# Group norm and attention on one core: V's tiles in two halves of 256 output channels

### What is the reference?

```python
h = _group_norm(x, gn_w, gn_b)                       # 32 groups
qkv = jnp.einsum('bchw,oc->bohw', h, qkv_w) + qkv_b[None, :, None, None]
q, k, v = jnp.split(qkv, 3, axis=1)                  # each reshaped to (B, N, C)
...
attn = jax.nn.softmax(jnp.einsum('bnc,bmc->bnm', q, k) * scale, axis=-1)
h = jnp.einsum('bnm,bmc->bnc', attn, v)
...
h = jnp.einsum('bchw,oc->bohw', h, proj_w) + proj_b[None, :, None, None]
return x + h
```

### What does the change do?

`product` takes a range of columns `cs`. `v_tile` makes a tile in two halves of 256 output channels: for each half all four products over the channels, into that half of the bank, with the same stationary tiles of `h_hi` and `h_lo` loaded for either half. `v_mm` is raised once per half, and those who wait for it wait for twice the count, so for whole tiles as before.

```diff
-        def product(bank, lhs, rhs, first, last, seeded=False):
+        def product(bank, lhs, rhs, first, last, seeded=False, cs=slice(0, CH)):
 
             (lh, ll), (rh, rl) = lhs, rhs
-            nc.tensor.matmul(ps[:, bank, :], lh, rh, start=first, stop=False, skip_group_check=seeded)
-            nc.tensor.matmul(ps[:, bank, :], lh, rl, start=False, stop=False, skip_group_check=seeded)
-            return nc.tensor.matmul(ps[:, bank, :], ll, rh, start=False, stop=last, skip_group_check=seeded)
+            nc.tensor.matmul(ps[:, bank, cs], lh, rh, start=first, stop=False, skip_group_check=seeded)
+            nc.tensor.matmul(ps[:, bank, cs], lh, rl, start=False, stop=False, skip_group_check=seeded)
+            return nc.tensor.matmul(ps[:, bank, cs], ll, rh, start=False, stop=last, skip_group_check=seeded)
...
-                for k in range(2):
-                    for t in range(2):
-                        mm = product(V_BANKS[m], (h_hi[:, left[k], t, ms], h_lo[:, left[k], t, ms]),
-                                     (pv_hi[:, right[k] + t, :], pv_lo[:, right[k] + t, :]),
-                                     k == 0 and t == 0, k == 1 and t == 1)
-                mm.then_inc(v_mm, 1)
+                for half in range(2):
+                    cs = slice(half * HC, (half + 1) * HC)
+                    for k in range(2):
+                        for t in range(2):
+                            mm = product(V_BANKS[m], (h_hi[:, left[k], t, ms], h_lo[:, left[k], t, ms]),
+                                         (pv_hi[:, right[k] + t, cs], pv_lo[:, right[k] + t, cs]),
+                                         k == 0 and t == 0, k == 1 and t == 1, cs=cs)
+                    mm.then_inc(v_mm, 1)
...
-                act.wait_ge(v_mm, at(b, NT, m + 1))
+                act.wait_ge(v_mm, at(b, 2 * NT, 2 * (m + 1)))
```

More of the change, by code:

```diff
@@ L796, in act_batch @@
             if nxt is not None:
-                act.wait_ge(v_mm, at(b, NT, NT))
+                act.wait_ge(v_mm, at(b, 2 * NT, 2 * NT))
                 h_hi_half(act, nxt, H_ORDER[0])
@@ L1097, in sp_batch @@
                 sp.dma_start(xs_a[:, :, :], one_batch(xv, nxt, slice(0, 2), slice(0, N))).then_inc(xa_in, 16)
-                sp.wait_ge(v_mm, at(b, NT, NT))
+                sp.wait_ge(v_mm, at(b, 2 * NT, 2 * NT))
                 for k, w in enumerate((wm_hi, wm_lo)):
```

### Where does the old version spend its time?

One profiled execution on the slowest core, in us unless ns is written; L12 is line 12 of the kernel. 1 busy time (PEld: TensorE's weight loads), 2 busy tenths in 40 slices (PEclk: granted clock), 3 DMA queues, 4 the chain that ended last, 5 costly groups with the idle time before them and its releaser, 6 DMA issues.

```text
span 2026.5 us, 25723 instructions
## 1 busy us (share of the span) xinstructions
PE 2007.2 (99%) x8864; PEld 1662.2 (82%) x8864; DVE 1629.6 (80%) x2058; ACT 930.0 (46%) x1262; POOL 356.4 (18%) x324
## 2 busy tenths in 40 slices
PE   8989999999999999999999999999999999999999
PEld 7778888888888888888888888888888888888887
DVE  6677896978879788796988969788797887969877
ACT  6444444544445453454544445444454544545441
POOL 4030120402103021030301204021030210303001
PEclk8999999999999999999999999999999999999999
DMA  5321424223242340514314242232513405142131
GB/s 220 143 94 41 168 94 166 93 83 128 89 172 87 124 148 28 186 72 165 115 49 158 93 166 93 85 132 83 181 78 124 154 22 186 72 172 107 58 130 42
DMA packets 59160, 233.12 MB, mean 115 GB/s; under 512 B 3328, under 2 KB 3328, under 8 KB 50944
## 3 DMA queue, kind: packets, MB, share of 16 engines
q1 hardware_dynamic: 59008, 232.80, 31.3%
q0 software_dynamic: 128, 0.01, 0.0%
HBM read 192.43 MB, written 40.37 MB: 115 GB/s over the span
## 4 chain that ended last, share of the span: by engine, by line
PE 98%; DVE 1%; issue 0%; ACT 0%; DMA 0%; POOL 0%; SPq 0%; DVEq 0%; POOLq 0%; ACTq 0%
PE ps L353 33%; PE ps L354 32%; PE ps L355 32%; DVE h_lo L311 0%; PE ps L403 0%; DVE acc L890 0%; DVE st L896 0%; DMA raw<-in_qkv_w 0%; PE ps L266 0%; PE ps L246 0%; POOL tot L1056 0%; DVE xs_b L330 0%; ACT h_hi L307 0%; DVE xs_b L927 0%; DVE ps L923 0%
## 5 line engine op out<-in xcount | busy, mean ns | idle before, releaser
L353 PE MATMUL ps<-pt_hi,v_hi 128*128 128x512 f32 x1024 | 398.3, 389 | 0.0
L354 PE MATMUL ps<-pt_lo,v_hi 128*128 128x512 f32 x1024 | 398.3, 389 | 0.0
L355 PE MATMUL ps<-pt_hi,v_lo 128*128 128x512 f32 x1024 | 398.3, 389 | 0.0
L353 PE MATMUL ps<-g_hi,h_hi 128*128 128x512 f32 x896 | 348.5, 389 | 0.0
L354 PE MATMUL ps<-g_lo,h_hi 128*128 128x512 f32 x896 | 348.5, 389 | 0.0
L355 PE MATMUL ps<-g_hi,h_lo 128*128 128x512 f32 x896 | 348.5, 389 | 0.0
L1056 POOL PARTITION_ALL_REDUCE tot<-acc x32 | 69.6, 2176 | 1273.5 <-DVE acc L890 1216.9
L353 PEld LDWEIGHTS ps<-pt_hi,v_hi 128*128 128x128 f32 x1024 | 192.3, 188 | 39.9
L355 PEld LDWEIGHTS ps<-pt_hi,v_lo 128*128 128x128 f32 x1024 | 192.3, 188 | 39.9
L354 PEld LDWEIGHTS ps<-pt_lo,v_hi 128*128 128x128 f32 x1024 | 192.3, 188 | 39.8
L890 DVE TENSOR_TENSOR acc<-acc,st 128x512 f32<-128x512 f32 x192 | 138.5, 721 | 86.2 <-ACT st L711 74.1
(11 more groups left out here) (121 smaller groups left out, 3219.6 us busy)
## 6 DMA issues: line engine op xcount, KB each, us to landing
res<-in_x SPq DMA_DIRECT2D x31, 1024.0 KB, 5.5
wm_hi<-wm_keep SPq DMA_DIRECT2D x15, 1792.0 KB, 7.5
wm_lo<-wm_keep SPq DMA_DIRECT2D x15, 1792.0 KB, 11.4
pv_hi<-pv_keep SPq DMA_DIRECT2D x16, 1536.0 KB, 6.3
pv_lo<-pv_keep SPq DMA_DIRECT2D x16, 1536.0 KB, 9.6
xs_b<-in_x SPq DMA_DIRECT2D x17, 1024.0 KB, 5.0
xs_a<-in_x SPq DMA_DIRECT2D x16, 1024.0 KB, 4.9
ob<-in_x SPq DMA_DIRECT2D x15, 1024.0 KB, 7.0
```

The lines of the kernel that those rows point to most:

```text
L353: nc.tensor.matmul(ps[:, bank, :], lh, rh, start=first, stop=False, skip_group_check=seeded)
L354: nc.tensor.matmul(ps[:, bank, :], lh, rl, start=False, stop=False, skip_group_check=seeded)
L355: return nc.tensor.matmul(ps[:, bank, :], ll, rh, start=False, stop=last, skip_group_check=seeded)
```

### How fast was the old version?

| | |
|---|---|
| time, median of 3 runs | 2030.85 us (2028.48 to 2031.24) |
| profiled execution, own time | 2028.25 us |
| its span in the trace | 2026.5 us |
| granted TensorE clock, mean of the span | 0.995 of full speed |
| PE (matmuls) busy | 2007.2 us, 99%, 8864 instructions |
| PEld (weight loads) busy | 1662.2 us, 82%, 8864 instructions |
| VectorE busy | 1629.6 us, 80% |
| ScalarE busy | 930.0 us, 46% |
| GpSimd busy | 356.4 us, 18% |

### What did the forecast say?

TensorE was taken to bound the kernel, with 98% of the span. V's 3,072 steps of 120.1 ns make 369 us instead of 348 us, 21 us more, 2051 us; predicted was 2050 us, between 2034 and 2078.

### Did it help?

Slower: a run takes 0.98% more time than it did.

| | before | after |
|---|---|---|
| time, median | 2031.05 us, 4 runs (2028.48 to 2032.07) | 2050.22 us, 4 runs (2050.00 to 2050.68) |
| span of the profiled execution | 2026.5 us | 2048.2 us |
| granted TensorE clock, mean | 0.995 | 0.994 |
| PE instructions, busy | 8864, 2007.2 us | 10400, 2027.2 us |
| PEld busy | 1662.2 us, 82% | 1742.1 us, 85% |

The ratio of the times is 1.0098, 95% interval 1.0085 to 1.011: slower by 17 to 22 us of 2031.

A forecast was written before the change was run, and what follows sets the result against it.

The forecast's parts named there:

- TensorE sets the end, and the finer signals bring nothing: Whole launch: PE has 98% of the span, V's cost is paid in full, and every reader waits for both halves.
- A step of 256 columns is 106.7 + 13.4 = 120.1 ns: V's halved matmuls: 106.7 ns of columns plus an unchanged 13.4 ns for each instruction, 369 us for 3,072 steps.
- The pace of the loads alone, 115 ns, is a floor just below: Setup's one-column products pace weight loads at 115 ns; V's pairs at that pace would give 354 us, launch 2037 us.
- the 6 us more of the prediction: V's stage: extra time were its pairs to run at the loads' 115 ns, 354 us against 348 us.
- 130 ns, were loads and columns to disturb each other: V's halved steps: 130 ns if loads and columns, nearly equally long, interfere, launch 2082 us; called less likely.
- No change, were the 13.4 ns a rate and the load hidden wholly: V's steps: 13.4 ns belongs to reading 512 columns, step halves to 113.4 ns, 2031 us; within 0.2% had chance 0.14.
- the 13.4 ns: V's 512-column step before the change: the part of 226.7 ns beyond 213.3 ns of columns, taken as each instruction's cost.
- The total of 21 us: Whole launch: V's matmuls grow from 348 to 369 us, 21 us more, giving 2051 us.

### Why was the prediction right?

The forecast was slower, 2050 us, and 2050.22 us were measured. The main cause is that V needed 1,536 more pairs of a weight load and a matmul for the same columns, on the engine that sets the end, and each such pair costs 13.3 ns beyond its columns. V's steps went from 226.7 ns for 512 columns to 120.0 ns for 256, two of which are 240.0 ns. V's stage went from 22.26 to 23.48 us an image, a whole image from 122.90 to 124.15 us. Over all 16 images the change is 18.5 us in the trace, and 19.2 us lie between the medians.

- *TensorE sets the end, and the finer signals bring nothing.* Right. The chain still gives TensorE 97% of the span. V's stage has no wait but one of the first image, for the group statistics (5.70 us before, 5.19 us after), and P times V kept its time (43.52 and 43.55 us an image). When the two halves of each product were put next to each other, with the signal at the end of the whole tile, the kernel took 2049.86 us.
- *A step of 256 columns is 106.7 + 13.4 = 120.1 ns.* Right; 120.0 ns were measured. It was a reading of two levels only, and the same number could have been wrong: a rate of 0.443 ns for each column fitted the step before as well. A part of 384 columns decided it: 173.3 ns a step, which is 160.0 + 13.3 and not 170.0. And with P times V halved instead of V, 192 more matmuls for each image took 2.55 us more, again 13.3 ns each, and the launch 2071.66 us.
- *The pace of the loads alone, 115 ns, is a floor just below.* Right in kind, but misread. The first of the 32 loads had started under a matmul of 512 columns; the 31 others follow at 112 ns. In parts of 128 columns, whose own columns are 53.3 ns, the step was 112 ns too. So 256 columns stand 8 ns above the floor. Halves at the pace of the loads would have taken 3,072 x 112 = 344 us, 4 us less than before, and not the 6 us more of the prediction. That V was cut in 384 and 128 made the launch 2122.27 us, with as many matmuls as the two equal halves.
- *130 ns, were loads and columns to disturb each other.* It did not come: 120.0 ns, with the next load starting with each matmul and shown for 0.19 us.
- *No change, were the 13.4 ns a rate and the load hidden wholly.* It did not come, as above, for full stationary tiles. But the one argument that the prediction had against it, a pace of the loads of 115 ns that lies above 113.4 ns, did not hold, since the loads follow at 112 ns. That this rival could be put aside ahead of the run was luck. With only 64 of the 128 stationary columns the halves did run at 113.3 ns, and the launch took 2028.48 us in its one run. So at 256 moving columns the cost depends on the stationary tile's width; whether on its load or on the rows of PSUM that the matmul writes, which were halved with it, is not shown.
- *The total of 21 us.* 19.2 us by the medians, with an interval of 17 to 22 us, and 18.5 us by the stages of the trace. The sum counted 13.4 ns for 1,536 pairs, which is 20.5 us. In the last image, where no small matmuls for group statistics stand in V's stage, the 96 additional pairs did cost 1.27 us, 13.3 ns each; in the 14 images between it and the first they cost 1.23 us, and in the first image, with its wait, nothing. That the forecast met 2050.22 us within 1 us is partly luck: its terms are 2 us off, and seven runs of the kernel before spread over 4 us.

The prediction took the 13.4 ns as a cost of each instruction. As a rule for full stationary tiles that held at 512, 384 and 256 columns. As an explanation it was not shown. With 64 stationary columns the excess was 6.6 ns at 256 moving columns but 16.7 ns at 512, and with 32 it was 11.1 ns at 256; no law that was tried gives all of these. What in the pair of load and matmul costs the 13.3 ns stays open. A matmul without a load of its own was not tried.

The Trainium skill, in "TensorE: Matmul & The Clock Gate", section "Back-to-back issue gap", gives N / 2.4 + 2.5 ns for an isolated matmul and about 131 ns as the sustained spacing at N = 512. By the first, an estimate, the steps would have been 109.2 ns for 256 columns and 215.8 ns for 512; the trace has 120.0 ns and 226.7 ns, which fit neither these nor the 131 ns, and the measurement decides. The same page's section "LDWEIGHTS (loading the stationary operand)" puts a load at its columns / 1.2, so 107 ns for 128, an estimate. The 112 ns between loads that follow each other without wide matmuls are near it, while the trace shows a single load for 0.19 us.

### What carries over to other kernels?

Where TensorE is the bottleneck, count pairs of load and matmul, and not only columns: take the distance between starts at the present width, subtract the columns at the granted clock, and multiply what is left by the number of pairs that a change adds. Check the new width against the pace of loads alone, which narrow matmuls somewhere in the same trace show (here 112 ns, with 128 columns as with one). Begin the count of such a row behind its first member, which may still stand under the wide matmul before it. Here that one step turned 112 ns into 115 ns, and so from below the 113.4 ns of a rival to above it. A finer signal could bring something only where a consumer starts on the first half and TensorE waits for it; neither was so here, and no kernel of that kind was run.

### What did the runs show of the hardware that was not expected?

A narrower stationary tile changes the pace without order. At 256 columns the step was 120.0 ns with 128 stationary columns, 113.3 ns with 64 and 117.8 ns with 32 (120.0 ns in two of eight tiles); at 512 it was 226.7 ns with 128 and 230.0 ns with 64. So a smaller stationary tile is not a clean way to take the load's cost away.

At the lower clock the excess is not seen. The windows view of TensorE in the kernel before, at the end of the setup (window, us, PE busy, granted clock, DMA share, GB/s):

```profile
38.00:40.00 2.00, 2.00 (x19) 0.94 1.02 430
40.00:41.00 1.00, 1.00 (x6) 0.50 0.88 373
...
42.00:44.00 2.00, 2.00 (x6) 0.50 1.08 459
```

The clock fell to its level of 1.2 GHz at about 40 us, while the engine was at the setup's products of one column. The first image's first products came under it; their timeline, same kernel:

```profile
42.93 0.63 PE L355 MATMUL ps<-h_hi,wm_lo 128*128 128x512 f32 x1
...
45.49 0.63 PE L355 MATMUL ps<-h_hi,wm_lo 128*128 128x512 f32 x1
```

Six steps take 2.56 us, 426.7 ns each, which is 512 columns at 1.2 GHz with nothing on top.
